# Three float32r passes for probabilities times values in the first attention, and Wo's sum in the values' PSUM bank in the second

## The edit

Stage A: the transposed probabilities and the scaled values are each split into a float32r high part and the remainder, and their product becomes three float32r passes in place of one float32 matmul. ScalarE copies the high part of the probabilities in every step, VectorE subtracts it from the bank in every step. The scaling by the reciprocal sum goes to ScalarE for odd steps. The high part of the values is a copy on ScalarE in every fourth step, the low part a subtraction on GpSimd. Stage B: Wo's sum goes to columns 256 to 383 of the bank OB, whose columns 0 to 255 hold the heads' outputs; its addition to X comes after the wait for the step's values; the gate's hidden products move from steps 6 to 8 to steps 7 to 9; the splitting of weights and of the shifted input moves to other steps; and the copy of prT in step 11 goes from ScalarE to VectorE. The tiles wo and fw are allocated in stage B only.

```diff
+DVE_COPIES = (10, 11)
+        WB = OB[:, 256:256 + DIM]
 # stage A, GpSimd
+                    def low_v(b, g):
+                        base = 64 * b
+                        at_least(pool, s_vgh, base + 4 * g + 4)
+                        pool.tensor_tensor(vg[1][:, g % 2, :, :], vgf[:, g % 2, :, :], vg[0][:, g % 2, :, :],
+                                           ALU.subtract).then_inc(s_vg, 4)
...
                         for g in range(A_HEADS):
+                            weigh_v(b, g)
...
+                            low_v(b, g)
 # stage A, TensorE
                             f = s - 3
                             if not (first and f < 0) and not (tail and f >= 0):
-                                pe.wait_ge(s_pn, base + f + 1)
...
+                                if f % 2:
+                                    pe.wait_ge(s_pn_act, base + f + 1)
                                 else:
-                                    at_least(pe, s_pe_act, base + f - 1)
+                                    pe.wait_ge(s_pn_dve, base + f + 2)
+                                at_least(pe, s_pt_lo, base + f - 1)
...
-                                pe.matmul(OB[:, :], vg[:, h % 2, j, :], probsT[:, h % 2, j, :],
-                                          start=(h == 0 and j == 0),
+                                pe.matmul(OB[:, :], vg[0][:, h % 2, j, :], probsT[0][:, h % 2, j, :],
+                                          start=(h == 0 and j == 0), stop=False)
+                                pe.matmul(OB[:, :], vg[0][:, h % 2, j, :], probsT[1][:, h % 2, j, :],
+                                          start=False, stop=False)
+                                pe.matmul(OB[:, :], vg[1][:, h % 2, j, :], probsT[0][:, h % 2, j, :], start=False,
                                           stop=(h == -1 and j == TILES - 1)).then_inc(s_av, 1)
 # stage A, ScalarE, in step s
                             f = s - 4
-                            if f % 2 == 1 and not (first and f < 0) and not (tail and f >= 0):
+                            if not (first and f < 0) and not (tail and f >= 0):
                                 g, i = divmod(f, TILES)
                                 act.wait_ge(s_pt, base + f + 1)
                                 at_least(act, s_av, base + 4 * (g - 1))
-                                nc.scalar.copy(probsT[:, g % 2, :, i * P:(i + 1) * P],
-                                               TBK[1][:, :].rearrange("p (j q) -> p j q", j=TILES)
-                                               ).then_inc(s_pe_act, 2)
+                                nc.scalar.copy(probsT[0][:, g % 2, :, i * P:(i + 1) * P],
+                                               TBK[f % 2][:, :].rearrange("p (j q) -> p j q", j=TILES)
+                                               ).then_inc(s_pt_hi, 1)
                             if not tail:
                                 act.wait_ge(s_nm, base + s + 1)
                                 at_least(act, s_pt, base + s - 3)
                                 nc.scalar.activation(probs[:, s % 4, :], LB[s % 4][:, :], ACT.Exp,
                                                      bias=nmx[:, s % 4:s % 4 + 1], scale=1.0,
                                                      accum_out=sums[:, s % 4:s % 4 + 1]).then_inc(s_exp, 1)
+                            f = s - 2
+                            if f % 2 and not (first and f < 0) and not (tail and f >= 0):
+                                act.wait_ge(s_rc, base + f + 1)
+                                nc.scalar.activation(probs[:, f % 4, :], probs[:, f % 4, :], ACT.Copy,
+                                                     scale=rsum[:, f % 4:f % 4 + 1]).then_inc(s_pn_act, 2)
+                            g, i = divmod(s, TILES)
+                            if i == 2 and not tail:
+                                act.wait_ge(s_vgf, base + 4 * g + 4)
+                                at_least(act, s_av, base + 4 * (g - 1))
+                                nc.scalar.copy(vg[0][:, g % 2, :, :], vgf[:, g % 2, :, :]).then_inc(s_vgh, 4)
 # stage A, VectorE, in step s
                             f = s - 4
-                            if f % 2 == 0 and not (first and f < 0) and not (tail and f >= 0):
+                            if not (first and f < 0) and not (tail and f >= 0):
                                 h, r = divmod(f, TILES)
-                                dve.wait_ge(s_pt, base + f + 1)
-                                at_least(dve, s_av, base + 4 * (h - 1))
-                                dve.tensor_copy(probsT[:, h % 2, :, r * P:(r + 1) * P],
...
+                                dve.wait_ge(s_pt_hi, base + f + 1)
+                                dve.tensor_tensor(probsT[1][:, h % 2, :, r * P:(r + 1) * P],
+                                                  TBK[f % 2][:, :].rearrange("p (j q) -> p j q", j=TILES),
+                                                  probsT[0][:, h % 2, :, r * P:(r + 1) * P],
+                                                  ALU.subtract).then_inc(s_pt_lo, 1)
                             f = s - 2
                             if not (first and f < 0) and not (tail and f >= 0):
                                 dve.wait_ge(s_exp, base + f + 1)
                                 dve.reciprocal(rsum[:, f % 4:f % 4 + 1], sums[:, f % 4:f % 4 + 1]).then_inc(s_rc, 1)
-                                dve.wait_ge(s_rc, base + f + 1)
-                                dve.tensor_scalar(probs[:, f % 4, :], probs[:, f % 4, :], rsum[:, f % 4:f % 4 + 1],
-                                                  None, ALU.mult).then_inc(s_pn, 1)
+                                if f % 2 == 0:
+                                    dve.wait_ge(s_rc, base + f + 1)
+                                    dve.tensor_scalar(probs[:, f % 4, :], probs[:, f % 4, :],
+                                                      rsum[:, f % 4:f % 4 + 1], None, ALU.mult).then_inc(s_pn_dve, 2)
                             if not tail:
                                 dve.wait_ge(s_lg, base + s + 1)
                                 dve.tensor_reduce(nmx[:, i:i + 1], LB[i][:, :], AX_X, ALU.max,
 # stage B, TensorE
                             pe.wait_ge(S["oev"], base + 4 * t)
-
-                            if k == 2 and (tail or last):
-                                pe.wait_ge(S["xw"], base - 16)
-                            elif k == 2 or (first and k == 6):
-                                pe.wait_ge(S["xlo"], base + 32)
-                            elif first:
-                                pe.wait_ge(S["xr"], base + 4 * (t - 1))
-                            else:
-                                pe.wait_ge(S[{6: "xnT", 10: "ge", 14: "u"}[k]], base)
...
-                                last_mm = pe.matmul(YB[:, 0:DIM], oTb[:, p, :], wo[:, layer % 2, p * DIM:(p + 1) * DIM],
+                                last_mm = pe.matmul(WB, oTb[:, p, :], wo[:, layer % 2, p * DIM:(p + 1) * DIM],
...
-                        elif k in (6, 7, 8):
-                            i = k - 6
+                        elif k in (7, 8, 9):
+                            i = k - 7
 # stage B, ScalarE
-                        if not (first and k == 0) and not (tail and k > 0) and k != 10:
+                        if not (first and k == 0) and not (tail and k > 0) and k not in DVE_COPIES:
 # stage B, VectorE
-                    if k in (1, 2) and not ends:
-                        shifted_low(base, k - 1)
-                    elif k == 6 and not ends:
+                    if k in (2, 3) and not ends:
+                        shifted_low(base, k - 2)
+                    if k == 3 and not ends:
                         split_high(it)
-                    elif k == 8 and not ends:
+                    elif k == 7 and not ends:
+                        split_table(it)
+                    elif k == 11 and not ends:
                         split_low(it)
-                    elif k == 10 and not ends:
-                        split_table(it)
...
-                        if k % 4 == 2 and not (first and t == 0) and not (tail and k > 2):
...
-                            dve.tensor_tensor(xt, YB[:, 0:DIM].unsqueeze(1), xt, ALU.add).then_inc(S["xr"], 4)
-                        if k == 10 and not tail:
+                        if k in DVE_COPIES and not tail:
...
                             dve.wait_ge(S["av"], base + k - 1)
+                        if k % 4 == 2 and not (first and t == 0) and not (tail and k > 2):
+                            tile, seq = ((TILES - 1, (it - 1) % BATCH) if k == 2 else (t - 1, it % BATCH))
+                            dve.wait_ge(S["wo"], base + 4 * t)
+                            xt = X[:, bass.ds(TILES * seq + tile, 1), :]
+                            dve.tensor_tensor(xt, WB.unsqueeze(1), xt, ALU.add).then_inc(S["xr"], 4)
```

(85 more changed lines are left out.)

## The program it belongs to

```python
# stage A: 16 heads of 8 channels, full attention over 512 tokens
logits = einsum('bhid,bhjd->bhij', q, k) * SCALE       # q, k with rope
logits = einsum('bhij,gh->bgij', logits, Wpre)         # heads mixed
attn = softmax(logits)
attn = einsum('bhij,gh->bgij', attn, Wpost)            # heads mixed again
out = einsum('bhij,bhjd->bhid', attn, v)
return out @ Wout.T + bout

# stage B: 6 layers
for i in range(6):
    x = attn_layer(shift_tokens(x), Wqkv[i], ...) @ Wo[i] + x   # 16 heads of 64, window 32
    xn = layernorm(shift_tokens(x)) * g + bln
    a, gate = split(xn @ W1 + b1)                                # 341 each
    x = a * gelu(gate) @ W2 + b2 + x
```

## The kernel as it stood

| | |
|---|---|
| median of 3 runs | 5147.69 us (5147.48 to 5149.05) |
| the profiled execution's own time | 5145.12 us |
| its span in the profile | 5143.3 us |
| mean granted TensorE clock | 0.992 |
| PE busy | 4691.1 us (91%) |
| PE weight loads | 3458.3 us (67%) |
| DVE busy | 4340.6 us (84%) |
| ACT busy | 3513.8 us (68%) |
| POOL busy | 2698.4 us (52%) |

### Its profile

The page is one execution under the profiler, slowest core; times in us unless marked ns, Lnnn a source line. Parts: engine busy times, 40 slices in busy tenths (PEclk is TensorE's granted clock), DMA queues, the critical chain, the costliest instruction groups (busy, mean ns, idle before and its releaser), DMA issues. The chain is left out here.

```text
span 5143.3 us, 131687 instructions
## 1 busy us (share of the span) xinstructions
PE 4691.1 (91%) x46304; PEld 3458.3 (67%) x46304; DVE 4340.6 (84%) x9857; ACT 3513.8 (68%) x11106; POOL 2698.4 (52%) x2522
## 2 busy tenths in 40 slices
PE   7999999997999999999999999999999999999996
PEld 4666666665677676766767667676766767676675
DVE  7888888887888888888888888888888888888886
ACT  3444444446777777777777777777777777777774
POOL 5555555555555555555555555555555555555552
PEclk9999999999999999999999999999999999999998
DMA  1000000002111121111211111111111111111111
GB/s 47 3 3 3 3 3 1 3 3 56 43 43 43 43 54 40 45 45 40 54 44 43 45 43 42 52 44 42 45 43 51 43 43 45 40 50 45 41 43 52
DMA packets 106090, 188.92 MB, mean 37 GB/s; under 512 B 20064, under 2 KB 26976, under 8 KB 105056
## 3 DMA queue, kind: packets, MB, share of 16 engines
q1 hardware_dynamic: 105440, 180.50, 13.3%
HBM read 25.23 MB, written 4.19 MB: 6 GB/s over the span
## 5 line engine op out<-in xcount | busy, mean ns | idle before, releaser
L1058 ACT ACTIVATE pr<-SB,nms,inv 128x96 f32<-128x96 f32 x3072 | 1280.7, 426 | 380.3 <-DVE nms L1228 376.9
L739 POOL TENSOR_TENSOR pr<-pr,rs 128x384 f32<-128x384 f32 x768 | 634.9, 827 | 1643.8 <-DVE rs L1237 1643.8
L723 POOL TENSOR_TENSOR rot<-rot,t 128x512 f32<-128x512 f32 x768 | 1031.3, 1343 | 5.2 <-DVE t L1149 5.2
L1024 ACT ACTIVATE sq<-Q 128x512 f32<-128x512 f32 x768 | 459.2, 598 | 483.0 <-PE Q L791 465.9
L789 PE MATMUL Q<-whi,xs_hi 128*128 128x512 f32 x1152 | 544.9, 473 | 190.6 <-DVE kT L1166 186.4
L1058 ACT ACTIVATION_READ_ACCUMULATOR pr<-SB,nms,inv 128x1 f32 x3072 | 610.7, 199 | 0.0
L1221 DVE TENSOR_REDUCE SB<-SB 128x4 f32<-128x384 f32 x768 | 432.1, 563 | 189.7 <-PE SB L819 182.3
L1147 DVE TENSOR_TENSOR rot<-Q,tab 128x512 f32<-128x512 f32 x768 | 531.0, 691 | 5.8 <-ACT sq L1024 4.6
L833 PE MATMUL OB<-prT,v 96*64 96x64 f32 x12288 | 527.3, 228 | 0.6 <-issue 0.6
L350 PE MATMUL OB<-probsT,vg 128*128 128x512 f32 x1024 | 525.8, 596 | 0.0
L1149 DVE TENSOR_TENSOR t<-Q,tab 128x512 f32<-128x512 f32 x768 | 522.4, 680 | 0.0
(11 more groups left out here) (147 smaller groups left out, 10207.4 us busy)
## 6 DMA issues: line engine op xcount, KB each, us to landing
v<-vt SPq DMA_DIRECT2D x384, 192.0 KB, 2.6
v<-vt SPq DMA_DIRECT2D x384, 128.0 KB, 2.4
v<-vt SPq DMA_DIRECT2D x288, 64.0 KB, 1.9
stage<-in_next SPq DMA_DIRECT2D x47, 224.0 KB, 3.0
v<-vz SPq DMA_DIRECT2D x96, 64.0 KB, 1.9
fw<-in_fw SPq DMA_DIRECT2D x6, 537.0 KB, 3.9
wo<-in_wo SPq DMA_DIRECT2D x6, 512.0 KB, 4.5
x_scratch<-x1s SPq DMA_DIRECT2D x8, 256.0 KB, 2.0
```

What stands on the lines that cost most here:

```text
L723: pool.tensor_tensor(rot[:, c, :], rot[:, c, :], t2[:, c % 2, :], ALU.add).then_inc(S["rot0"], 1)
L739: pool.tensor_tensor(pr[:, k % 2, :, :], pr[:, k % 2, :, :], rs[:, k % 2, :].unsqueeze(2).to_broadcast([P, 4, KEYS]), ALU.mult).then_inc(S ...
L1024: nc.scalar.activation(sq[:, c % 2, :], UNIT[c][:, :], ACT.Square).then_inc(S["sq"], 1)
L1058: nc.scalar.activation(pr[:, k % 2, unit, :], SH[:, h, j * KEYS:(j + 1) * KEYS], ACT.Exp, bias=nms[:, k % 2, unit:unit + 1], scale=inv[:, ...
```

## Timing with the edit

Slower: a run takes 12.2% more time than it did.

| | before | after |
|---|---|---|
| median | 5148.36 us | 5775.75 us (5774.93 to 5778.37) |
| ratio | | 1.122 (95% interval 1.12 to 1.1239) |
| span of the profiled execution | 5143.3 us | 5773.3 us |
| first subtraction of the shifted input in stage B's first iteration | 1177.3 us | 1890.4 us |
| the same in its last iteration | 4934.3 us | 5572.6 us |

The kernel became 12% slower. The first subtraction of the shifted input stands ahead of stage B's loop in both kernels and divides the change: up to it the kernel after took 713.1 us longer, and behind it 83.1 us less (3882.9 us in place of 3966.0 up to the end of the span). In the last iteration the change has moved this subtraction one step later, so the last row does not compare like with like.

The account below looks back on a forecast made before the run. The prediction took a one-step loop between ScalarE and VectorE to bound stage A, in place of TensorE. 5148 + 680 (stage A) - 48 (stage B) = 5780 us; it predicted 5770 us, 5620 to 5900 in 8 of 10 cases.

Parts of the forecast that it names:

- this loop: Stage A, ScalarE and VectorE: a closed loop of one step, about 3.53 us a step against 2.20, +680 us.
- 0.61 us from the scaling to the maximum: Stage A, VectorE: the distance from the scaling to the row maximum, priced at 0.61 us of a 3.37 us loop.
- The way from the subtraction to the scaling: Stage A: from the start of VectorE's PSUM operation to the scaling, priced at 0.78 us.
- a plain step without the copy of the values: Stage A: the links of the loop added up, priced at 3.37 us.
- That copy: Stage A, ScalarE: the copy of the values' high part each fourth step, adding 0.14 us a step.
- the cheaper product on TensorE: Stage A: the cheaper product on TensorE was said to pay nothing there.
- a lower granted clock: Stage A, high side: TensorE, idle in a good third of each step, could be granted a lower clock; no size given.
- Stage B's gain: Stage B: one copy off ScalarE beside GELU and the FFN's bank freed from Wo, about 1 us an iteration, -48 us.
- the sum of 5780: Whole kernel: 5148 + 680 - 48 = 5780 us.

## Review

### Why the prediction was right on the whole, and where it was wrong

The main cause of the 12% is the order of work in stage A. VectorE subtracts the copied high part of step s-4 before it takes the maximum of step s, ScalarE makes the copy of the next step only behind the exponential of step s, and the exponential needs that maximum. So both engines pass one step's work back and forth, without overlap, and every step waits for it. With the subtraction moved behind the maximum, and no work removed, the kernel took 5368.69 instead of 5775.75 us: 407 us of stage A's loss of 713 to 718 us. The kernel before took 5143.77 to 5148.36 us beside the different runs, so differences between runs are good to some 5 us.

- The prediction found this loop in the program order and added up its links from the rows of before: 3.53 us a step, against 2.20 before, +680 us in 512 steps. The loss was 713 to 718 us: 5775.75 us for the whole change against 5057.77 us for its part in stage B alone, where the kernel before took 5148.36 and 5143.77 us. So the mechanism was right and this term was 33 to 38 us too small.
- The term was too small because it left out the steps that carry other work. In the kernel after, plain steps (such as the 49th to the 60th of a sequence's 64) go round in 2.69, 3.87, 3.43 and 3.88 us from maximum to maximum, 3.47 in the mean. The mean over six of the eight sequences is 3.61, because some of the 64 steps also carry work of the next sequence or of the last one (the longest, the 40th, takes 5.71 us). In the kernel before the same two means are 2.02 and 2.21. The prediction compared a plain step of after with the mean of before. The 0.14 us that this leaves out, in 512 steps, are 72 us; they were offset in part by a loop priced 0.06 us too high and by 2.20 for 2.21.
- The loop was priced too high in one link: 0.61 us from the scaling to the maximum. In the kernel before that distance holds a short wait for TensorE. The scaling at 700.17 us ended at 700.66, the logits' last pass at 700.74, and the maximum began at 700.78:

```profile
700.34 0.40 PE L328 MATMUL Q<-kA_lo,qg_hi 128*128 128x512 f32 x1
```

In the kernel after this link took 0.40 us (651.28 to 651.68). The way from the subtraction to the scaling took 0.87 us instead of 0.78, and a plain step without the copy of the values 3.28 us instead of 3.37. That copy added 0.74 us to every fourth step instead of 0.58.
- A second program order stood hidden behind the first, and the prediction did not name it: ScalarE copies the values' high part in the third step of a head and waits for a product that TensorE makes in the fourth. Beside the loop it cost 13.9 us in 800; once the loop was opened, 140.0 us in 800. With the copy one step later as well the kernel took 5169.14 us. Together the two orders account for 407 + 200 = 607 of the 718 us. The cause of the last 111 us stays open. Their place is known: plain steps take 2.13 us there against 2.02 before, and the mean of all steps is 2.46 against 2.21, so about half of the rest lies in the steps with other work. TensorE still waits there for ScalarE's scaling (76.8 us in 800), and VectorE's scaling takes 0.685 us against 0.558 before.
- It said that the cheaper product on TensorE pays nothing. With two of three passes left out the kernel took 5734.59 us, 41 us less, at an even lower granted clock (0.79 for 0.85 in stage A). That is near nothing: 0.08 us a step for work of 0.47 us or more, at the 0.23 to 0.24 us that a pass took from start to start at the full clock.
- It named a lower granted clock as the risk on the high side. The clock did fall, to 0.85 in stage A, between 150 and 1800 us. At 700.70 and 700.93 us two passes of 512 columns began 0.23 us apart; after a wait of 3.38 us for the scaling two such passes began 0.43 us apart, which is the level of 1.2 GHz:

```profile
700.70 0.40 PE L364 MATMUL OB<-probsT_lo,vg_hi 128*128 128x512 f32 x1
700.93 0.40 PE L366 MATMUL OB<-probsT_hi,vg_lo 128*128 128x512 f32 x1
...
705.40 0.89 PE L352 MATMUL PB<-ident,probsA 128*128 128x128 f32 x4 [3.38 <-ACT probsA L428]
...
706.52 0.63 PE L364 MATMUL OB<-probsT_lo,vg_hi 128*128 128x512 f32 x1
706.95 0.63 PE L366 MATMUL OB<-probsT_hi,vg_lo 128*128 128x512 f32 x1
```

The Trainium skill, TensorE: Matmul & The Clock Gate, section "Wait — 56ns, not 53.3ns?", gives 426.7 and 215.7 ns from start to start for matmuls of 512 columns at 1.2 and 2.4 GHz. The trace agrees at the lower level; at the higher one it has 0.23 us, some 8% more, and the measured figure is the one used here. No run changed the clock alone. That two passes less in each step gave only 41 us shows that TensorE had room in the loop, and so speaks against the clock as a cause.
- TensorE's longest wait in the profile of after, its matmuls' wait for ScalarE's scaling of odd steps (244.6 us in 800), was not the cause. With this scaling on VectorE the kernel took 5821.24 us, 45 us more.
- Stage B's gain was under-sized and put down in part to a wrong reason. The forecast was 48 us, from the copy of prT taken off ScalarE beside GELU in step 11 and from the bank that Wo's sum leaves free. Stage B's part alone gave 86 us, and with that copy put back on ScalarE 115 us (5029.66 us against 5144.98 for the kernel before). So the copy costs 28 us where it was moved to, because VectorE sets that step once the exponentials have come.
- The forecast of 5770 us, and the sum of 5780, lie closer to 5775.75 us than their terms deserve, and that part is luck: 33 to 38 us too little loss in stage A and 38 us too little gain in stage B cancelled.
- Where stage B gained instead is seen in the lengths of its steps, from maximum to maximum on VectorE, in the mean over 44 iterations: step 6 fell from 7.54 to 6.14 us, step 7 from 4.72 to 4.35, step 14 from 7.95 to 7.67, step 4 from 5.35 to 5.07 and step 3 from 5.10 to 4.89, while step 11 grew from 6.12 to 6.47 and step 10 from 5.00 to 5.27; steps 0 to 2, with the shifted input, won 0.87 us and lost 0.93. Step 6 of before shows how, on TensorE:

```profile
2027.19 2.02 PE L902 MATMUL YB<-wo,oTb 128*128 128x128 f32 x16 [0.70 <-issue]
2029.14 0.69 PE L833 MATMUL OB<-prT,v 96*64 96x64 f32 x16
2030.66 0.50 PE L843 MATMUL YB<-xn_hi,w_hi 128*128 128x512 f32 x1 [0.83 <-DVE X L1246]
```

TensorE waits 0.83 us until VectorE has taken Wo's sum out of YB, before the gate's product may write there. With Wo's sum in columns of its own and the gate's product a step later this wait no longer shows among TensorE's waits. It is less than the 1.40 us that step 6 lost, and which of the two moves gives how much was not tried.

### What to carry to other kernels

When a change adds a handover between two engines, write down each engine's order of work for one step and look for a loop: if A's work of step s waits for B's of step s, and B's of s waits for A's of s-1, the step costs at least the sum of the links, whatever the buffers and however idle the engines. Such a loop is priced from the old trace, by distances from start to start that hold no wait for a third engine (here one did: 0.61 us in place of 0.40). Compare a plain step with a plain step, or a mean with a mean (here the mix left out 0.14 us a step). The loop is opened by moving one instruction behind the one that feeds the other engine. After the first such order is mended, look at the waits again: the next one (here a copy that waits for a product of the step after it) was nearly invisible before.

### What the runs showed of the hardware

- VectorE's scaling of 128x512 float32 numbers from SBUF to SBUF depends on GpSimd. In the kernel with all scalings on VectorE, between 300 and 1100 us, the 122 scalings with no GpSimd operation beside them took at most 0.49 us each, and the 95 with one took 0.48 to 1.47 us. The mean of all rose to 0.696 us from the 0.487 us of the kernel after, where 4 of 111 fell beside one; this is some 45 us more in 800, and that kernel was slower. The subtractions and the maxima of the same kernel, which read PSUM, never took more than 0.694 us. The Trainium skill, SBUF — State Buffer, section "Who interferes with whom", says that VectorE and GpSimd share a pair of ports of SBUF, that a tensor_scalar in a two-port mode takes them as an exclusive lock, and that an operation with at most one input in SBUF outside these modes doesn't contend. The trace agrees with both, 0.48 to 1.47 us for the first and at most 0.694 us for the second; that the scaling runs in such a mode is inferred from this and not seen in a row.
- A VectorE operation that follows at once on the same engine starts up to 0.09 us before the recorded end of the one before it (650.41 us plus 0.69 against 651.01 us for the reciprocal), and a copy on ScalarE starts 0.68 us after an exponential whose two records last 0.69 and 0.19 us. A sum of recorded durations would have made the loop longer than it is; distances from start to start gave it right.
